# A fused conditional FFN block: attention ahead of the code additions, zero spreads ahead of mixing, the bias matmul last in its group

**Profiler page.** The page is one execution under the profiler, slowest core; times in us unless marked ns, Lnnn a source line. Parts: engine busy times, 40 slices in busy tenths (PEclk is TensorE's granted clock), DMA queues, the critical chain, the costliest instruction groups (busy, mean ns, idle before and its releaser), DMA issues.

```text
span 492.8 us, 6894 instructions
## 1 busy us (share of the span) xinstructions
PE 477.1 (97%) x2165; PEld 385.8 (78%) x2165; DVE 388.4 (79%) x592; ACT 269.6 (55%) x472; POOL 323.9 (66%) x262
## 2 busy tenths in 40 slices
PE   4799999999999999999999999999999999999997
PEld 3678888878887888887788888888788777887875
DVE  3499999989999889999898999999965443543331
ACT  4567787656657665666766656666646321312110
POOL 1878897669999878999977999999859200000000
PEclk9999999999999999999999999999999999999999
DMA  8464553340000001000003000000002010010112
GB/s 324 152 213 130 170 171 109 150 170 2 1 1 1 2 7 80 0 2 0 0 3 132 40 0 1 1 2 1 2 27 85 1 43 33 32 44 22 44 46 82
DMA packets 10691, 28.64 MB, mean 58 GB/s; under 512 B 1184, under 2 KB 1312, under 8 KB 9248
## 3 DMA queue, kind: packets, MB, share of 16 engines
q1 hardware_dynamic: 10512, 27.95, 15.9%
q10 hardware_dynamic: 144, 0.26, 0.1%
HBM read 24.01 MB, written 4.19 MB: 57 GB/s over the span
## 4 chain that ended last, share of the span: by engine, by line
PE 90%; POOL 4%; issue 2%; DVE 2%; ACT 1%; DMA 1%; ACTq 0%; POOLq 0%; DVEq 0%
PE psum L408 37%; PE psum L420 19%; PE psum L500 9%; PE psum L443 7%; PE psum L395 3%; PE psum L509 2%; PE psum L488 2%; PE psum L381 2%; PE psum L453 1%; PE psum L463 1%; PE psum L473 1%; PE psum L431 1%; POOL hid L780 1%; POOL acc L774 1%; PE psum L393 1%
## 5 line engine op out<-in xcount | busy, mean ns | idle before, releaser
L408 PE MATMUL psum<-mixed,wgu 128*128 128x512 f32 x896 | 245.4, 392 | 0.2 <-DVE wgu L899 0.2
L869 DVE SCALAR_TENSOR_TENSOR acc<-psum,kc,acc 128x512 f32<-128x512 f32 x336 | 234.7, 743 | 3.3 <-PE psum L408 2.6
L408 PEld LDWEIGHTS psum<-mixed,wgu 128*128 128x128 f32 x896 | 166.9, 188 | 36.0 <-DVE wgu L899 0.6
L792 POOL TENSOR_TENSOR resid<-resid,part 128x512 f32<-128x512 f32 x112 | 145.0, 1294 | 5.0 <-ACT part L608 4.9
L420 PE MATMUL psum<-hid,wd 128*128 128x512 f32 x448 | 138.0, 392 | 1.4 <-POOL hid L780 1.4
L596 ACT ACTIVATE acc<-psum,kc 128x512 f32<-128x512 f32 x112 | 76.6, 684 | 79.4 <-PE psum L408 73.2
L774 POOL TENSOR_TENSOR acc<-acc 128x512 f32<-128x512 f32 x56 | 73.3, 1310 | 42.2 <-ACT acc L586 41.2
L420 PEld LDWEIGHTS psum<-hid,wd 128*128 128x128 f32 x448 | 83.5, 188 | 21.1 <-DVE acc L869 3.2
L880 DVE SCALAR_TENSOR_TENSOR resid<-psum,kc,resid 128x512 f32<-128x512 f32 x112 | 82.9, 742 | 1.2 <-PE psum L420 1.2
L608 ACT ACTIVATE part<-psum,kc 128x512 f32<-128x512 f32 x112 | 76.1, 680 | 1.6 <-PE psum L420 1.5
L780 POOL TENSOR_TENSOR hid<-acc,hid 128x512 fp32r<-128x512 f32 x56 | 72.5, 1295 | 0.7 <-ACT hid L601 0.7
(11 more groups left out here) (105 smaller groups left out, 337.8 us busy)
## 6 DMA issues: line engine op xcount, KB each, us to landing
load<-codes SPq DMA_DIRECT2D x22, 256.0 KB, 3.4
resid<-codes SPq DMA_DIRECT2D x20, 256.0 KB, 2.9
load<-x_rows SPq DMA_DIRECT2D x4, 1024.0 KB, 6.1
resid<-x_phase SPq DMA_DIRECT2D x4, 1024.0 KB, 5.0
out<-part SPq DMA_DIRECT2D x16, 256.0 KB, 2.0
load<-k_raw SPq DMA_DIRECT2D x1, 1024.0 KB, 4.8
load<-lora_a SPq DMA_DIRECT2D x1, 1024.0 KB, 6.9
load<-lora_b SPq DMA_DIRECT2D x1, 1024.0 KB, 4.7
```

Source lines behind the costliest of these rows:

```text
L408: last = pe.matmul(t, wgu_v[:, it, kind, g, :], mixed_v[:, tb % 2, half, g, :], start=(half == 0), stop=(half == 1))
L792: pool.tensor_tensor(r, r, part[:, n % 3, :].rearrange("p (b o) -> p b o", b=BB), ALU.add).then_inc(added, 1)
L869: dve.scalar_tensor_tensor(a, bank(name, u, g), sgu[:, u % IT, kind, g:g + 1], a, ALU.mult, ALU.add).then_inc(freed["dve"], 1)
```

**Timings so far.**

| what | value |
|---|---|
| median of 3 runs | 494.44 us |
| the profiled execution's own time | 494.52 us |
| its span in the trace | 492.8 us |
| TensorE matmul (PE) busy | 477.1 us, 97% |
| VectorE (DVE) busy | 388.4 us, 79% |
| GpSimd (POOL) busy | 323.9 us, 66% |
| ScalarE (ACT) busy | 269.6 us, 55% |
| PE in the first two of 40 slices (12.3 us each), in tenths | 4, 7 |
| DMA in the first slice | 324 GB/s, busy share 8 tenths |
| sizes of first loads (one each) | start 337.5 KB, keep 326.0 KB, zeros 256.0 KB, x_rows 1024.0 KB, codes 256.0 KB a tile |

**Computes.**

```python
def cond(x, embedding, W0, b0, W1, b1, W2, b2, weight, bias_k):
    h = gelu(embedding @ W0 + b0)
    h = gelu(h @ W1 + b1)
    att = softmax(h @ W2 + b2)                              # 64 x 8
    agg_w = einsum('bk,koi->boi', att, weight[..., 0])      # a 32 x 32 block for each batch
    agg_b = att @ bias_k
    return einsum('boi,bih->boh', agg_w, x) + agg_b[:, :, None]

def ffn(x, ...):                                            # codes, zeros, scales by groups of 128
    gate = silu(x @ dequantize(gate_w))                     # 512 -> 1792
    up = x @ dequantize(up_w)
    return (gate * up) @ dequantize(down_w)                 # 1792 -> 512

x = x + ffn(cond(x, cond_128, ...))
x = x + lora_linear(grouped_conv(x, cond_128) + bias)       # the second layer
```

**Modification.**

- The additions of the first codes (VectorE) stand behind the attention, not ahead of it; in the ring all six first zero tiles stand between the attention and the first mixing tile. None stands between the mixing tiles any more.
- In a mixing group the four block matmuls come first and the bias matmul last; so the group starts when the blocks are there, and waits for the bias rows before its last matmul.
- The diagonal blocks of token block 0 are written by VectorE as one product with a 0/1 mask ("quarter"), not by four copies on ScalarE.
- ScalarE's copy of the bias rows (`bias_hi`) of token block 0 stands at the first mixing tile, behind ScalarE's work on both zero tiles of the down codes.
- The first load is split: w0, emb and b0 come in one transfer, the rest of `start` in a second.

```diff
--- before.py
+++ after.py
@@ -31,7 +31,6 @@
 HBUF = LAG + 1
 SLOTS = 8
 AHEAD = 2
-CODES_FIRST = 3
 MIX_AT = 7
 POOLED = 2
 
@@ -40,9 +39,10 @@
 LORA_A_AT, LORA_B_AT = (1, 2), (4, 6)
 
 
+FIRST = 128 + B + 1
 START = dict(w0=128, emb=B, b0=1, w1=128, b1=1, w2=KX, b2=KX, cw=128, fside=1, sel=128, own=B // 4, one=B)
 CONV_W = 3 * P
-KEEP = dict(ident=128, delta=32, wmix=32 * KX, gate=4 * GB, sgu=IT * 2 * G, sd=C * IT, bias=C, bk=32)
+KEEP = dict(ident=128, delta=32, wmix=32 * KX, gate=4 * GB, sgu=IT * 2 * G, sd=C * IT, bias=C, bk=32, quarter=4)
 
 
 def spans(widths):
@@ -104,13 +104,10 @@
     add("act", "hid", 1)
     add("act", "logit")
     add("dve", "ctx")
-    codes(2)
     add("dve", "att")
-    codes(CODES_FIRST)
+    codes(3 * AHEAD)
     for c in range(G):
         add("dve", "mix", 0, c)
-        codes(1)
-    codes(3 * AHEAD)
     second = second_layer()
     for u in range(UNITS + LAG):
         tb, it = divmod(u, IT)
@@ -236,7 +233,7 @@
         staged = part
 
 
-        start_in, keep_in, zeros_in, conv_in = sem("start_in"), sem("keep_in"), sem("zeros_in"), sem("conv_in")
+        first_in, start_in, keep_in, zeros_in, conv_in = sem("first_in"), sem("start_in"), sem("keep_in"), sem("zeros_in"), sem("conv_in")
         codes_in = [sem(f"codes_in{s}") for s in range(SLOTS)]
         rows_in = sem("rows_in")
         resid_in = [sem(f"resid_in{t}") for t in range(TB)]
@@ -324,7 +321,8 @@
                     sp.wait_ge(filled, place[("mix", tb - 1, G - 1)] + 1)
                 sp.dma_start(xrow, x_rows[tb]).then_inc(rows_in, 16)
 
-            sp.dma_start(acc_f[:, 0:START_W], start).then_inc(start_in, 16)
+            sp.dma_start(acc_f[:, 0:FIRST], start[:, 0:FIRST]).then_inc(first_in, 16)
+            sp.dma_start(acc_f[:, FIRST:START_W], start[:, FIRST:]).then_inc(start_in, 16)
             sp.dma_start(kc[:, :], keep).then_inc(keep_in, 16)
             load_codes(0)
             load_rows(0)
@@ -388,13 +386,13 @@
                     if tb == 0:
                         pe.wait_ge(memsets, 3)
                     pe.wait_ge(rows_in, 16 * (tb + 1))
+                    pe.wait_ge(blocks_ready, tb + 1)
+                for n in range(4):
+                    pe.matmul(t[:, n * P:(n + 1) * P], xrow[:, n, c * P:(c + 1) * P], blocks[:, n, :],
+                              start=(n == 0), stop=False)
+                if c == 0:
                     pe.wait_ge(ab_lo, tb + 1)
-                    pe.wait_ge(blocks_ready, tb + 1)
-                pe.matmul(t, onesr[:, :], abr[:, :], start=True, stop=False)
-                for n in range(4):
-                    last = pe.matmul(t[:, n * P:(n + 1) * P], xrow[:, n, c * P:(c + 1) * P],
-                                     blocks[:, n, :], start=False, stop=(n == 3))
-                last.then_inc(filled, 1)
+                pe.matmul(t, onesr[:, :], abr[:, :], start=False, stop=True).then_inc(filled, 1)
 
             def project(u, kind, g):
 
@@ -511,11 +509,12 @@
 
             for (kind, *at), _ in ring:
                 if kind == "hid" and at[0] == 0:
-                    pe.wait_ge(start_in, 16)
+                    pe.wait_ge(first_in, 16)
                     pe.matmul(claim("hid", 0)[:, 0:B], first("w0"), first("emb"),
                               start=True, stop=True).then_inc(filled, 1)
                 elif kind == "hid":
                     is_freed(pe, "hid", 0)
+                    pe.wait_ge(start_in, 16)
                     pe.matmul(claim("hid", 1)[:, 0:B], first("w1"), hid_t[:, 0, :],
                               start=True, stop=True).then_inc(filled, 1)
                 elif kind == "logit":
@@ -567,7 +566,7 @@
             act.wait_ge(memsets, 1)
 
             act.activation(soft[0:1, 3:4], blocks[0:1, 0, 0:1], ACT.Gelu).then_inc(warm, 1)
-            act.wait_ge(start_in, 16)
+            act.wait_ge(first_in, 16)
 
             def bias_hi(tb):
                 act.wait_ge(abf_ready, tb + 1)
@@ -624,10 +623,7 @@
             def place_blocks(tb):
 
                 act.wait_ge(agg_ready, tb + 1)
-                if tb == 0:
-                    act.wait_ge(warm, 3)
-                if tb:
-                    act.wait_ge(filled, place[("mix", tb - 1, G - 1)] + 1)
+                act.wait_ge(filled, place[("mix", tb - 1, G - 1)] + 1)
                 for j in range(4):
                     r = slice(S * j, S * j + S)
                     last = act.activation(blocks[r, :, r], agg[r, 4 * tb:4 * tb + 4, :], ACT.Copy)
@@ -691,6 +687,8 @@
             for (kind, *at), _ in ring[:place["gate", 0, 0]]:
                 if kind == "hid":
                     is_filled(act, "hid", at[0])
+                    if at[0]:
+                        act.wait_ge(start_in, 16)
                     act.activation(hid_t[:, at[0], :], bank("hid", at[0])[:, 0:B], ACT.Gelu,
                                    bias=first(("b0", "b1")[at[0]])).then_inc(freed["act"], 1)
                 elif kind == "logit":
@@ -705,10 +703,9 @@
                     down_to_float(at[0])
                 elif kind == "zero" and at[1] == 2:
                     keep_down(at[0])
-                elif kind == "att":
-                    bias_hi(0)
-                    place_blocks(0)
                 elif kind == "mix":
+                    if at[1] == 0:
+                        bias_hi(0)
                     mixed_hi(0, at[1])
             act.wait_ge(conv_in, 16)
             act.activation(convw[:, 0, :], conv_f, ACT.Copy).then_inc(conv_hi, 1)
@@ -983,6 +980,14 @@
                     is_freed(dve, "att")
                     chain(mixing_terms(dve, 0))
                     dve.tensor_reduce(agg[:, 0:4, :], terms, AX.X, ALU.add).then_inc(agg_ready, 1)
+                    dve.wait_ge(agg_ready, 1)
+                    dve.wait_ge(warm, 3)
+                    dve.wait_ge(memsets, 1)
+                    dve.tensor_tensor(
+                        blocks[:, :, :].rearrange("p n (j o) -> p n j o", j=4),
+                        agg[:, 0:4, :].unsqueeze(2).to_broadcast([P, 4, 4, S]),
+                        kept("quarter").unsqueeze(1).unsqueeze(3).to_broadcast([P, 4, 4, S]),
+                        ALU.mult).then_inc(blocks_ready, 1)
                 elif kind == "mix":
                     mixed_lo(0, at[1])
             dve.wait_ge(conv_hi, 1)
@@ -1056,7 +1061,8 @@
         gate=np.repeat(d["L1_ffn_gate"].T.reshape(4, 4, 1, GB), R, axis=2).transpose(1, 2, 0, 3).reshape(P, 4 * GB),
         sgu=sgu.reshape(2, G, IT, P).transpose(3, 2, 0, 1),
         sd=phase_cols(d["L0_ffn_down_s"]).transpose(2, 1, 0),
-        bias=d["L1_ffn_bias"].reshape(P, C), bk=d["L0_cond_bias_k"])
+        bias=d["L1_ffn_bias"].reshape(P, C), bk=d["L0_cond_bias_k"],
+        quarter=np.repeat(np.eye(4, dtype=np.float32), R, axis=0))
     guw = np.stack([d["L0_ffn_gate_w"], d["L0_ffn_up_w"]]).reshape(2, G, P, IT, P).transpose(3, 2, 0, 1, 4)
     dw = phase_cols(d["L0_ffn_down_w"]).reshape(IT, P, 1, C, P)
     codes = np.concatenate([guw, dw], axis=2).reshape(IT, P, 3, 512).transpose(0, 2, 1, 3).reshape(3 * IT, P, 512)
```

**Predicted.** GpSimd's chain was taken to set the matmul stretch's start; about 3 us gained by TensorE became a stall and the late bias copy left GpSimd at +0.06 us, giving 494.4 us, range 493.2 to 496.6.

**Effect.** Run time stayed within half a per cent, up by 0.17%.

| | time, us (median, lowest to highest) | runs |
|---|---|---|
| before | 494.59 (494.33 to 494.86) | 20 |
| after | 495.35 (494.64 to 497.86) | 20 |

The ratio after to before is 1.0017, with a 95% interval of 1.0010 to 1.0023: the change made the kernel slower, by 0.76 us. The profiled execution after took 495.56 us (span 493.7), that of before 494.52 us (span 492.8).

A forecast was written before the change was run, and what follows sets the result against it.

The forecast's parts named there:

- GpSimd's chain: GpSimd from bias pieces L295 and L300 to first product L774: sets the matmul stretch's start; L300's end, 16.09 us, counts.
- the bias copy: ScalarE's L577, 0.63 us between L295 and L300: behind both down zero tiles, ends near 14.85, L300 near 16.15.
- the code load: Load for the second down zero tile: 3.56 MB up to and including it, at 324 GB/s about 11 to 12 us.
- the spread: Step between cast and copy of the second down zero tile: about 0.9 us; all three end near 14.2.
- the gain at the front: Before the attention and mixing: L295 starts some 2.3 us earlier, near 9.7; TensorE reaches gate tiles about 3 us earlier.
- one stall ahead of the first down matmul: TensorE ahead of the first down matmul: its 3 us gained become a stall, as GpSimd stands where it stood.
- The forecast's way to the slow side: TensorE loses its faster state in that stall: some 5 us at the slower rate cost about 2.2 us, 496.6 us.

**Why the prediction missed.**

**What was forecast.** 494.4 us, no change, because GpSimd's chain was read as what sets the start of the matmul stretch, and the bias copy was reckoned to put it back to where it stood (+0.06 us). It measured 495.35 against 494.59: slower by 0.76 us.

**Main cause.** GpSimd's chain is the two pieces of the bias rows, the mixed weights of token blocks 1 to 3, the first product of gate and up, and the low half that the first down matmul reads. The change put ScalarE's copy of the bias rows, which stands between the two pieces, behind ScalarE's work on the second tile of down codes. In the profile after, the copy starts at 14.98 us and not at 14.12, GpSimd's second bias piece ends at 16.91 and not at 16.09, and GpSimd, which then works without a pause, starts its first product at 32.32 and not at 31.43. The first down matmul follows at 35.75 and not at 34.85, and behind it TensorE has no slack: the span is 0.9 us longer. With nothing but 0.95 us of idle work added to GpSimd's chain, the kernel before took 495.35 us, 0.86 more than beside it, with its first down matmul at 35.74. That is the change's loss without the change. And it is the copy's place that does it: moved ahead again in the changed kernel, between ScalarE's cast of that tile and its copy back, it let the second piece end at 15.40, the product start at 30.80 and the first down matmul at 34.20. In all six traces in which GpSimd's chain is whole the first down matmul stands 3.37 to 3.43 us behind the start of the product, whatever TensorE did before. With one token block's mixed weights left out of the chain, the changed kernel took 493.83 us; its first down matmul, 1.76 us earlier, no longer waited, but 0.93 of that came from an earlier front in that execution.

**The step that failed** is the size of one term, not the mechanism: when ScalarE is done with the second tile of down codes and can take up the bias copy. The forecast had the code load land in 11 to 12 us (its sum goes by 12.1) and put 0.6, 0.9 and 0.6 us behind it for the cast, the spread and the copy back, so that the bias copy would begin near 14.2 and GpSimd's piece end near 16.15. The copy began at 14.98, 0.8 us later, and the piece ended at 16.91. About 0.4 us of this is the load, which landed at 12.46. The cast ran from 12.48 to 13.11, as reckoned. About 0.45 us is the spread, which began 0.14 us behind the cast and took 1.21 us in the chain of waits, because TensorE was still at its slower pace (0.77 us for its first matmul, 0.47 at the faster one). The copy back gave some of it back: the bias copy began 0.5 us behind the spread.

Two things were left out: the split first load puts every later load about 0.5 us back in the issuing queue (the first code load is issued at 2.12 us, at 1.64 before), which an average of 324 GB/s over the first slice does not show; and TensorE's pace in the spread. Nor is the term the same in every execution. In the execution with the conv weights moved early the cast began as late, at 12.50, but the spread ran at the faster pace, and the bias copy began at 14.50; in that with GpSimd's chain shortened the load was there by 12.09 and the pace faster, the copy began at 14.09, and the piece ended at 16.04, no later than before. How much of the late landing is the issue's isn't shown: in the six traces with the split the cast begins between 12.09 and 12.90, and no run has the split undone.

**Right: the gain at the front is real and is not paid out.** The attention came 2.05 us earlier (2.3 forecast), and TensorE reached the gate tiles at 20.67 us and not at 23.52, 2.85 us earlier (about 3 forecast). **Wrong: where the gain goes.** The forecast made it one stall ahead of the first down matmul. In the trace it is gone before that: TensorE stands idle for 2.24 us up to 26.32, while ScalarE waits for VectorE's subtraction for the second layer's conv weights, then works at the half clock to about 30.3, and begins the eight matmuls ahead of the first down matmul at 33.07 us, where the kernel before begins them a little earlier:

```profile
32.96 1.99 PE L408 MATMUL psum<-mixed,wgu 128*128 128x512 f32 x8
```

Only the last 0.7 to 0.8 us is a wait for GpSimd. So with GpSimd on time this execution would have had its first down matmul near 35.0 (33.07 and the 1.89 us that the kernel before takes from there), the same as before and no better.

**Right, but not as told: the clock.** The forecast's way to the slow side was a stall of TensorE ahead of the first down matmul that costs the faster state, some 2.2 us. In the changed kernel's profile the clock did fall to 0.50, from 26.9 to 30.3 us, but behind the other stall, and it cost nothing, since TensorE would have waited for GpSimd anyway. The runs agree: the eight of the changed kernel's 20 whose mean granted clock is that of the profiled execution, 0.997, have a median of 495.06 us, the other twelve, at 0.998 to 1.000, of 495.39. The cost shows where the fall comes behind the first down matmul. In each profiled execution the time less the start of the first down matmul is ("conv weights early" moves ScalarE's copy and VectorE's subtraction for the conv weights ahead of mixing's first eviction, which takes the stall near 24 us away):

| kernel | first down, us | time, us | difference | clock behind it |
|---|---|---|---|---|
| before | 34.85 | 494.52 | 459.7 | 1.00 |
| after | 35.75 | 495.56 | 459.8 | 1.00 |
| before, GpSimd 0.95 us late | 35.74 | 495.26 | 459.5 | 1.00 |
| after, chain shortened | 33.99 | 493.70 | 459.7 | 1.00 |
| after, chain shortened, conv weights early | 33.01 | 492.97 | 460.0 | 1.00 |
| after, bias copy early | 34.20 | 495.53 | 461.3 | falls to 0.50 |
| after, both early | 33.39 | 494.83 | 461.4 | falls to 0.50 |
| after, conv weights early | 35.17 | 497.04 | 461.9 | 0.50 already |

So in these executions the time is the start of the first down matmul plus 459.5 to 460.0 us, and 1.6 to 2.1 us more (against 459.75) where the clock falls behind it. This also says why taking the stall away (conv weights early) made the changed kernel slower, 496.86: GpSimd still sets the start, TensorE waits 4.37 us ahead of it, and the longer wait costs the clock.

**A reading to be careful with.** The list of waits of the kernel after puts the wait ahead of the first down matmul (L418) down to one of VectorE's additions of gate and up tiles (L866):

```profile
PE psum L418 <- DVE acc L866: 0.7, 1, 0.7
```

VectorE's addition ended at 35.54 and GpSimd's low half at 35.64, so both are near. That it was GpSimd is shown by two runs. With GpSimd's chain shortened, the first down matmul starts at 33.99 with no wait, when the same addition, the third of its row, has just begun (33.87 to 34.61). And with nothing but idle work added to GpSimd in the kernel before, the list names VectorE as well.

**Left open.** The changed kernel's runs spread by over 3 us, those of before by 0.5. Between the traces taken, the landing of the code load, TensorE's pace in mixing and the clock's fall differ; the run at 497.86 has no trace, and its mean granted clock, 0.997, is that of seven others, so which of these made it isn't shown. Nor was a kernel tried that keeps the early front, a short GpSimd chain and the right result.

**What to carry to other kernels.**

Moving a group of work ahead pays only if the chain that ends last moves with it. Here that chain ran through an engine that is busy 66% of the time, by way of one copy of 0.6 us on a third engine, which the new order put behind a load. When an order is changed, list for each engine what now stands ahead of the piece that the gating chain waits for, price a load by when it lands in a trace, with the issues ahead of it, and price the work behind it at the pace that the engine has there. Then look at where the lead of the engine that you freed is spent: here a stall behind VectorE's subtraction, and the half clock after it, took all of it. A stall that is given to TensorE in exchange may cost more than its length, if the clock falls behind it.

**What the runs showed of the hardware.**

**VectorE waits for a GpSimd instruction to end.** The subtraction for the conv weights (128x384, both inputs in SBUF) took 0.97 us before, 2.77 after, 1.12 with the bias copy early, 1.30 with the conv weights early and 2.18 with both. In the timeline of the kernel after, with the GpSimd instruction that was running:

```profile
22.08 2.38 POOL L282 TENSOR_TENSOR load<-att_rows,kc 128x1024 f32<-128x1024 f32 x1
22.11 2.77 DVE L994 TENSOR_TENSOR convw<-acc,convw 128x384 fp32r<-128x384 f32 x1
```

It ends 0.42 us after GpSimd's instruction (24.88 and 24.46). It does so in all eight traces, by 0.41 to 0.42 us: with the bias copy early it started at 22.20, in the middle of a GpSimd instruction that ended at 22.91, and ended at 23.32. So its length is set by what was left of GpSimd's instruction. How long it takes with GpSimd idle no run shows; VectorE's product for the diagonal blocks (128x512, two SBUF inputs as well) took 0.69 us at 12.42 in the kernel after, with GpSimd idle. VectorE's additions that read one input from PSUM kept 0.74 us beside GpSimd's work (L866 at 24.80). The Trainium skill, "SBUF — State Buffer", section "Who interferes with whom", has this rule: a VectorE instruction with two SBUF inputs contends with a GpSimd instruction that reads SBUF, for a shared port pair that is an exclusive lock, so that issue order decides which of the two blocks. The trace agrees: GpSimd's instruction started first, at 22.08, and the subtraction, started at 22.11, ended only behind it.

**The clock after idle time.** In the kernel after, TensorE was idle from 24.08 to 26.32 us, and the granted clock fell from 1.00 (2.4 GHz) to 0.50 (1.2 GHz) near 26.9, when the engine had begun again; it rose near 30.3. With the bias copy early the engine was idle for 1.98 us up to 34.20, and the clock fell near 35.1 and rose near 38.5. With the conv weights early it fell near 32.8, in the middle of a wait of 4.37 us. So the fall can come behind the wait, on work that is ready. In the first 20 us the column is of no help: in the kernel before it reads 1.00 throughout, while the same bias matmul took 0.77 us at 16.34 and 0.48 at 21.27; there the durations tell the pace.
